# TensorE reads a dispatched tile's expert into its register one tile ahead

**Trace summary.** The page is one execution under the profiler, slowest core; times in us unless marked ns, Lnnn a source line. Parts: engine busy times, 40 slices in busy tenths (PEclk is TensorE's granted clock), DMA queues, the critical chain, the costliest instruction groups (busy, mean ns, idle before and its releaser), DMA issues.

```text
span 782.8 us, 17217 instructions
## 1 busy us (share of the span) xinstructions
PE 701.3 (90%) x4706; PEld 606.5 (77%) x4706; DVE 556.5 (71%) x1717; ACT 449.1 (57%) x1439; POOL 360.0 (46%) x476
## 2 busy tenths in 40 slices
PE   4899799998859889999999999999997899999991
PEld 2699789897748677787787778778875799899981
DVE  5766877677566857878886786888665954777754
ACT  5534446566446657767676776767775412566630
POOL 3267215455137655345444434534442464355544
PEclk9999999999999999999999999999999999999996
DMA  9424129973402100000000000000002442444446
GB/s 324 197 101 143 59 82 273 281 240 113 162 0 67 56 1 2 1 1 2 0 0 0 0 0 0 0 0 0 1 2 92 180 152 93 115 127 130 122 148 216
DMA packets 40822, 68.14 MB, mean 87 GB/s; under 512 B 9985, under 2 KB 27873, under 8 KB 39457
## 3 DMA queue, kind: packets, MB, share of 16 engines
q1 hardware_dynamic: 33936, 48.15, 19.9%
q0 software_dynamic: 6816, 19.15, 6.4%
HBM read 41.85 MB, written 28.63 MB: 90 GB/s over the span
## 4 chain that ended last, share of the span: by engine, by line
PE 46%; issue 21%; POOL 14%; DVE 12%; DMA 3%; ACT 3%; SPq 0%; POOLq 0%; DVEq 0%; ACTq 0%
PE B L462 12%; PE B L464 9%; PE B L463 9%; POOL prob L1863 8%; POOL qsb L1857 3%; PE B L888 2%; PE B L735 2%; PE B L857 2%; DVE nmax L1665 2%; DVE B L1664 1%; PE B L607 1%; DMA yt_d<-yb,dest 1%; PE B L873 1%; PE B L679 1%; PE B L778 1%
## 5 line engine op out<-in xcount | busy, mean ns | idle before, releaser
L1863 POOL TENSOR_TENSOR prob<-prob,rcp 128x512 f32<-128x512 f32 x96 | 98.8, 1040 | 150.7 <-DVE rcp L1670 150.6
L1171 ACT ACTIVATE prob<-B,nmax 128x128 f32<-128x128 f32 (+1 forms) x256 | 106.1, 432 | 33.7 <-DVE nmax L1665 33.6
L1820 POOL DMA_INDIRECT yt_d<-yb,dest x78 | 77.2, 990 | 86.7 <-ACT yb L1103 73.7
L1801 POOL DMA_INDIRECT xs_d<-xn,slot x64 | 66.5, 1039 | 50.5 <-issue 30.1
L1665 DVE TENSOR_REDUCE nmax<-B 128x2 f32<-128x512 f32 (+1 forms) x96 | 66.4, 691 | 3.3
L1270 DVE TENSOR_TENSOR qtl<-B,qth 128x512 fp32r<-128x512 f32 x32 | 22.1, 689 | 63.4 <-ACT qth L1161 63.4
L462 PE MATMUL B<-we_h,rxh 128*128 x156 | 58.1, 373 | 5.3 <-DVE rxl L1270 2.8
L888 PE MATMUL B<-ident,prob 128*128 128x128 f32 x384 | 57.2, 278 | 0.3 <-ACT pt L1179 0.3
L1171 ACT ACTIVATION_READ_ACCUMULATOR prob<-B,nmax 128x1 f32 x256 | 55.1, 215 | 0.0
L857 PE MATMUL B<-ident,qsb 128*128 128x128 f32 x256 | 40.7, 283 | 15.9 <-POOL qsb L1857 15.9
L1090 ACT ACTIVATE rsilu<-B 128x176 f32<-128x176 f32 x78 | 24.8, 318 | 49.5 <-PE B L464 49.5
(11 more groups left out here) (243 smaller groups left out, 2420.7 us busy)
## 6 DMA issues: line engine op xcount, KB each, us to landing
xs<-xs_d SPq DMA_DIRECT2D x78, 136.0 KB
yg<-yt_d SPq DMA_DIRECT2D x16, 256.0 KB, 4.7
we_raw<-in_we SPq DMA_DIRECT2D x4, 704.0 KB, 9.7
xs_d<-in_padrows SPq DMA_DIRECT2D x16, 136.0 KB, 3.1
keep_d<-web SPq DMA_DIRECT2D x8, 256.0 KB, 3.0
yg_kv<-yt_d SPq DMA_DIRECT2D x8, 256.0 KB, 2.7
web<-keep_d SPq DMA_DIRECT2D x2, 1024.0 KB, 9.8
out<-x SPq DMA_DIRECT2D x16, 128.0 KB, 3.3
```

The costliest lines, as they stand in the source:

```text
L1171: last = fn(prob[:, u, i * w:(i + 1) * w], B[u][:, i * w:(i + 1) * w], ACT.Exp, bias=nmax[:, u, i:i + 1], accum_out=rsum[:, u, i:i + 1])
L1801: G.indirect_dma_start(out=xs_d[:, :], out_offset=bass.IndirectOffsetOnAxis(slot[:, t, j:j + 1], 0), in_=xn[:, t, :], in_offset=None).then ...
L1820: G.indirect_dma_start(out=yt_d[:, :], out_offset=bass.IndirectOffsetOnAxis(dest[:, s % 4:s % 4 + 1], 0), in_=yb[:, s % NY, :], in_offset= ...
L1863: G.tensor_tensor(place, place, rcp[:, u, 0:nh].unsqueeze(2).broadcast_to([P, nh, 512 // nh]), ALU.mult).then_inc(g_n, 1)
```

**Old kernel.**

| what | value |
|---|---|
| time, median of 3 runs | 789.31 us (788.81 to 790.67) |
| profiled execution, its own time | 784.72 us |
| profiled execution, its span | 782.8 us |
| TensorE busy in the span | 701.3 us (90%) |
| VectorE busy | 556.5 us (71%) |
| ScalarE busy | 449.1 us (57%) |
| register loads of TensorE (L742) | 78, median 302 ns |

**Task.**

```python
scores = jax.nn.sigmoid(xf @ gate_w.T)
topk_w, topk_idx = jax.lax.top_k(scores, TOP_K)            # 2 of 8
...
shared_out = jax.nn.silu(xf @ shared_wg.T) * (xf @ shared_wu.T) @ shared_wd.T
h = jax.nn.silu(jnp.einsum('td,efd->etf', xf, exp_wg)) * jnp.einsum('td,efd->etf', xf, exp_wu)
all_out = jnp.einsum('etf,edf->etd', h, exp_wd)
picked = all_out[topk_idx, jnp.arange(T)[:, None]]
routed_out = (topk_w[..., None] * picked).sum(axis=1)
...
x = x + 0.5 * ffn(layernorm(x)); x = x + attn(layernorm(x)); x = x + 0.5 * ffn(layernorm(x))
```

**Modification.** The register load of a tile leaves the head of `rup`. The loads of the first two tiles stand ahead of the loop and of the first transposes; in the loop, the load of tile s+2 stands behind the up products of tile s+1 and ahead of the hidden transposes of tile s. The number of loads and everything else stay as they were.

```diff
+                def expert_of(s):
+                    expert[s] = pe.value_load(tab_e[0:1, s:s + 1], min_val=0, max_val=NE - 1)
+
                 def rup(s):
-                    expert[s] = pe.value_load(tab_e[0:1, s:s + 1], min_val=0, max_val=NE - 1)
                     pe.wait_ge(v_rx, S0 + s + 1)
                     if s >= 2:
                         pe.wait_ge(v_rh, S0 + s - 1)
...
                 pe.wait_ge(v_tab, f + 1)
                 pe.wait_ge(g_pad, f + 1)
+                expert_of(0)
+                expert_of(1)
                 rx(0)
                 rx(1)
                 rup(0)
...
                         rx(s + 2)
                     if s + 1 < NS:
                         rup(s + 1)
+
+                    if s + 2 < NS:
+                        expert_of(s + 2)
                     if s < NS:
                         rht(s)
                     if s >= 1:
```

**Estimate beforehand.** The prediction took TensorE's array as almost always busy and its instruction queue as just as full, so steady state gains little. From 789.3 us, minus 2.6 gained, plus 1.0 lost, it forecast 787.7 us, between 783.5 and 790.6.

**After the run.** About level: a run takes 0.40% less time than it did.

| | before | after |
|---|---|---|
| median of 15 runs each | 788.36 us (784.10 to 791.92) | 785.13 us (780.54 to 787.67) |
| ratio after to before, 95% interval | | 0.9960 (0.9941 to 0.9979) |
| profiled execution, its own time | 784.72 us | 785.13 us |
| its span | 782.8 us | 783.1 us |

The kernel became faster by 0.4%, which is 3.1 us of 788.36 us (1.7 to 4.7 us by the interval). They are read by stage, tile against tile.

A forecast was written before the change was run, and what follows sets the result against it.

The forecast's parts named there:

- The hole moves: Dispatched tiles of both feed-forwards, steady state: the 0.8 us load moves from ahead of up products to ahead of transposes, not removed.
- most of the 8 us comes back: Steady state, 78 tiles: if TensorE's queue does wait, about 0.1 us per tile is mostly regained, ending near 781 us.
- The rival to the other side: Both feed-forwards: later transposes lengthen the way to the down products by 0.05 us per tile; 3.9 us lost, 791.6 us.
- The gain where the queue waits: First feed-forward: loads run inside stalls on transposes or down products; a quarter of 10.4 us idle, 2.6 us gained.
- The loss ahead of the loops: Start of each feed-forward: two loads ahead of the first transposes cost about 0.5 us each, 1.0 us in all.

**Why the prediction was right, and where its terms were off.**

The prediction was 787.7 us, 1.6 us faster than before, as a sum of three terms: nothing in steady state, 2.6 us gained where TensorE's instruction queue waits anyway, and 1.0 us lost to two loads ahead of the first transposes. Measured were 3.1 us less (1.7 to 4.7 by the interval), 785.13 against 788.36 us. The direction and the main mechanism were right: in steady state nothing was gained, and the time came where the queue waits. The sum came near in part by luck. Its gain of 2.6 us was a quarter of a row that was misread; about 1.2 us of that kind was found in the feed-forward that the row is of, half of it in the first turns. Loads that became shorter, which were not in the sum, gave some 0.8 us more there. The loss of 1.0 us was right for one feed-forward and not for the other.

**The cause of the outcome.** The change takes no work away. TensorE's instruction queue sets the pace of a tile, so in steady state a load costs the same wherever it stands, and only where that balance is broken does its place matter. A tile took 2.12 us before and after in the steady part of the second feed-forward. With the load made twice in the new place it took 2.80 us, and the kernel 834.71 us; so a load there is not hidden. With one load per feed-forward, the address work of the other tiles gone with it, a tile took 1.99 us and the kernel 778.00 us; so the array could go faster. What was gained, as far as the traces tell, came from the first turns and from the later tiles of the first feed-forward. With the change in the first feed-forward alone the kernel was 2.5 us faster (0.6 to 4.4), with it in the second alone 0.6 us (2.8 faster to 1.6 slower, so not shown by the time).

**"The hole moves" was right.** The prediction read from the queue that about 1.4 us of issuing and 0.8 us of load fill the period of a tile, so that the 0.1 us in which the array had caught up would only change its place. In the trace after, the first up product lost its extra time (0.25 to 0.16 us), and the first hidden transpose and the first down product took it over (0.15 and 0.19 us, where their neighbours take 0.11 and 0.12). The 0.8 us were a little much: the load made twice added 0.69 us per tile. The load's own record shows 0.30 us of it. The Trainium skill's page Perfetto Trace Analysis, under Sequencer-only Instruction, says that the profile reports only the execution of such an instruction, and not its wait on a semaphore or the semaphore's update behind it. The trace agrees, in that 0.30 us on record go with 0.69 us of cost; address work and the assertion behind the load, 0.15 and 0.02 us on record, are a part of the rest, and what makes up the other 0.22 us is not shown.

**The rival "most of the 8 us comes back" fell.** It asked for a queue that waits in steady state, and the second load at 0.69 us per tile shows that it does not. The rival to the other side, later transposes that cost 0.05 us in each tile, fell as well: a tile took 2.12 us before and after.

**The gain where the queue waits, predicted at 2.6 us, was about 1.2 us of the kind that was forecast.** The prediction let the load run inside a stall of the queue on the transposes or the down products. The term was a quarter of 10.4 us in 24 gaps ahead of the up and down products of the first feed-forward, read as idle time of the array. That view adds the gaps of the array and of its weight loads, which run beside the products; of the 10.4 us, the array had 0.8 us in 2 gaps, and the weight loads 9.6 us in 22. That a quarter of it lay near what was gained is luck.

In the first feed-forward, the first turns gave 0.64 us of this kind (below). Tiles 3 to 38 took 79.37 us before and 77.62 us after (84.73 - 5.36 and 82.34 - 4.72), 1.75 us less. Of this, the last six tiles gave 0.80 us. There the load had stood ahead of up products that the array was waiting for, behind a tile held up by VectorE; one such tile gave 0.61 us and another 0.30, and the other four together lost 0.1. But the load of the first of them was itself slow, 566 ns in place of 300, so that some 0.27 us of the 0.80 is not the place, by an estimate from these two numbers, and about 0.5 us is. Tiles 25 to 32 gave 0.56 us in that other way alone, which was not foreseen: the loads themselves became shorter. Between 143 and 182 us they took 376 ns in the median and 732 at most before, and 304 and 359 after. What made most of them slow were stores. With the stores of the down weights put behind the loop and the loads left in the old place, loads took 300 ns in the median there, and tiles 25 to 32 took 14.72 us, against 15.36 before and 14.80 after. The rest, 0.44 us in tiles 18 to 25, lies among waits for results to land that vary between executions, and is not assigned.

**The loss ahead of the loops, predicted at 1.0 us, was 0.6 us.** In the first feed-forward the two loads cost 0.58 us from the last shared product to the first up product, as forecast. In the second the first rows had not landed, and in the trace after the loads ran in that wait (663.5 to 664.7, the first transpose at 666.2).

**The first turns were not looked at.** In the first feed-forward, tiles 0 to 3 take 4.72 us where they took 5.36. In the second, the kernel with the change there alone takes 4.80 us for them where before took 5.36; the profiled execution of the whole change took 6.03, with the clock at its lower level (granted 0.50) in these tiles. Four of the five kernels with a load ahead of the transposes there showed that clock in their traces and none of the three without, so the 0.6 us of the second feed-forward may not be the usual case. In the first turns the queue waits for the operands of the first down products. Before, the load of tile 3 came behind that wait and ahead of up products for which everything else was ready; now it runs ahead of it. That it is this load, and not those of the first three tiles, is shown by a kernel that moved only those three: 5.26 us for the same tiles, and as a whole no gain that the runs show (ratio 1.0000, 0.9976 to 1.0023). Its turns from tile 0 to tile 2 were shorter (2.60 against 3.10 us), but from the end of that wait to tile 3 it took 1.47 us as before (1.45), where the whole change takes 0.93. This gain is of the kind that was forecast, but the prediction had read the steady part for its place and one row for its size, did not look at the turns in which the queue still waits, and had no term for those of the second feed-forward.

In sum, 0.58 us lost and 0.64 and 1.75 gained in the first feed-forward make 1.8 us. With the 0.56 us that the second gained where it was changed alone it is 2.4 us, within the interval of the measured 3.1; with the 0.67 us that it lost in the profiled execution after, it is 1.1 us, below the interval. Which is usual stays open.

**What to carry to other kernels.**

Before moving an instruction of an engine's queue to hide it, ask whether the queue or the engine sets the pace: doubling the instruction in the new place answers it in one run, and a queue without a wait hides nothing, whatever stands around it. Such an instruction belongs ahead of a wait that the queue has to make anyway, or behind the longest work of the engine; at the start of a pipeline, where waits are long, its place matters most. A queue that is the limit is relieved only by instructions that are not there. And before idle time is priced, take the array's own gaps apart from those of its weight loads: here 0.8 us of 10.4 were the array's.

**What the runs showed of the hardware.**

A register load from memory on the chip took 300 ns on record in quiet stretches, and up to 732 ns in the kernel before while stores of 256 KB were under way beside it; in the kernel with the change in the second feed-forward alone one took 1226 ns in its first. Heavy traffic by itself does not do it. In the first feed-forward of before, between 106 and 143 us, the DMA engines were over 90% busy during 13 of 18 loads, and two of the 18 took over 330 ns; between 143 and 182 us, beside the stores, they were so during 16 of 17, and 13 took over 330 ns. In the new place, between 143 and 182 us, they were so during 5 of 17, and one took over 330 ns. These counts are worked out from the transfers and loads on record. That the stores are the cause of most of it is shown by the kernel with the stores behind the loop, where one of 16 loads took over 330 ns there, and the three beside the moved stores took 611 to 918. They are not the only one: in that kernel a load took 538 ns at 118.3 us, ahead of any of them. How a store delays a load on the chip is not shown.

The Trainium skill's page DMA: Bandwidth & Descriptors, under Latency and other measured facts, gives some 600 ns as the least that such a load takes, without saying from which memory. The record here is half of that, 295 ns at the shortest; what a load costs in TensorE's queue, 0.69 us, is near it.
